# Rows of node numbers in three score stages: copied to all partitions by the transfer in place of a TensorE product

### What does this kernel compute?

```python
# layer 0, eight heads
scores = jnp.einsum('ehd,ehd->eh', k[src], q[dst]) * COEF
...
# layer 2, four heads, both directions of each edge; ek, eq are cos(log(t + 1) * w + b)
k = jnp.concatenate([Kn, ek], axis=1).reshape(-1, H, DK)
q = jnp.concatenate([Qn, eq], axis=1).reshape(-1, H, DK)
att = jnp.einsum('ehd,ed->eh', k, q.sum(axis=1)) / SQRT_DK
...
att, v = edge_msgs(K[row], Q[col], V[row], e1, e2)
att_i, v_i = edge_msgs(K[col], Q[row], V[col], e2, e1)
```

### Which lines change?

The row of 512 slot numbers is loaded with a source that is repeated for each partition, so that it lands in all 128 partitions of SBUF (`every`, four buffers). The product with ones, its two PSUM buffers and its semaphores go. VectorE's comparison waits for the transfer and reads SBUF, and the next row's load waits for the comparison (`hot`) in place of the product (`spread`). The timed stages' part:

```diff
@@ -2381,7 +2366,7 @@
         slot = ph.sb("slot", [P, ST + R * U, PW])
         logt = ph.sb("logt", [P, ST, 3])
         wt, bt = ph.sb("wt", [P, TD]), ph.sb("bt", [P, TD])
-        lo_row = ph.sb("lo_row", [1, R, U * P])
+        every = ph.sb("every", [P, R, U * P])
         hotT = ph.sb("hotT", [P, R, U, P])
         idx = ph.sb("idx", [P, R, U], I32)
         vk = ph.sb("vk", [P, R, U, 2 * PROJ + TD])
@@ -2390,8 +2375,6 @@
         q_time = ph.sb("q_time", [P, R, U, DK])
         prod = ph.sb("prod", [P, 2, U, W])
         q = [ph.ps(f"q{u}", [P, U, P]) for u in range(R)]
-        every = [ph.ps(f"every{u}", [P, U * P]) for u in range(2)]
-        spread = ph.sems("spread", R)
         loaded, prepared, logged, released = ph.sem("loaded"), ph.sem("prepared"), ph.sem("logged"), ph.sem("rel")
         row_in, picked, hot = ph.sems("row_in", R), ph.sems("picked", R), ph.sems("hot", R)
         gathered, asked, mult = ph.gather_sems(R), ph.sems("asked", R), ph.sems("mult", R)
@@ -2404,7 +2387,7 @@
         @block.sync
         def _(sp):
             def fetch_row(start, u):
-                sp.dma_start(lo_row[:, u, :], lo_rows[ds(start, U * P)].unsqueeze(0)).then_inc(row_in[u], 16)
+                sp.dma_start(every[:, u, :], lo_rows[ds(start, U * P)].partition_broadcast(P)).then_inc(row_in[u], 16)
 
             def stream(n, u):
                 sp.wait_ge(gathered[u], (n + 1) * (16 * U))
@@ -2423,7 +2406,7 @@
             with nc.sync.Fori(0, last_round) as it:
                 for u in range(R):
 
-                    sp.wait_ge(spread[u], it + 1)
+                    sp.wait_ge(hot[u], it + 1)
                     fetch_row(it * (R * U * P) + (R + u) * (U * P), u)
                     stream(it, u)
             for u in range(R):
@@ -2495,9 +2478,9 @@
             V = nc.vector
 
             def make_hot(n, u):
-                dve.wait_ge(spread[u], n + 1)
+                dve.wait_ge(row_in[u], n * 16 + 16)
                 dve.wait_ge(asked[u], n)
-                V.tensor_scalar(hotT[:, u, :, :].rearrange("p a b -> p (a b)"), every[u % 2][:],
+                V.tensor_scalar(hotT[:, u, :, :].rearrange("p a b -> p (a b)"), every[:, u, :],
                                 c["iota_p"][:], None, ALU.is_equal).then_inc(hot[u], 1)
 
             def turns_scaled(n, u):
@@ -2575,19 +2558,8 @@
 
         @block.tensor
         def _(pe):
-            def spread_row(n, u, free=True):
-
-                pe.wait_ge(row_in[u], n * 16 + 16)
-                if free:
-
-                    pe.wait_ge(hot[(u + 2) % R], n + u // 2)
-                nc.tensor.matmul(every[u % 2][:], c["ones"][0:1, :], lo_row[:, u, :], start=True, stop=True
-                                 ).then_inc(spread[u], 1)
-
-            def ask(n, u, following=None):
-
-                if following:
-                    spread_row(*following)
+            def ask(n, u):
+
                 nb = load_blocks(nc.tensor, blocks, n * R + u)
                 pe.wait_ge(hot[u], n + 1)
                 pe.wait_ge(mult[u], n)
@@ -2599,13 +2571,11 @@
                                             start=False, stop=(j == U - 1))
                 last.then_inc(asked[u], 1)
 
-            for u in range(2):
-                spread_row(0, u, free=False)
             with nc.tensor.Fori(0, last_round) as it:
                 for u in range(R):
-                    ask(it, u, (it + (u + 2) // R, (u + 2) % R))
+                    ask(it, u)
             for u in range(R):
-                ask(last_round, u, (last_round, u + 2) if u + 2 < R else None)
+                ask(last_round, u)
 
 
 def fold_direction(nc, name, agg, both, first):
```

More of the change, by code:

```diff
@@ L791, in make_hot @@
             def make_hot(n, u):
-                dve.wait_ge(spread[u], n + 1)
+                dve.wait_ge(row_in[u], n * 16 + 16)
                 dve.wait_ge(asked[u], n)
-                nc.vector.tensor_scalar(hotT[:, u, :, :].rearrange("p a b -> p (a b)"), every[u % 2][:],
+                nc.vector.tensor_scalar(hotT[:, u, :, :].rearrange("p a b -> p (a b)"), every[:, u, :],
                                         c["iota_p"][:], None, ALU.is_equal).then_inc(hot[u], 1)
```

### Where does the old version spend its time?

One profiled execution on the slowest core, in us unless ns is written; L12 is line 12 of the kernel. 1 busy time (PEld: TensorE's weight loads), 2 busy tenths in 40 slices (PEclk: granted clock), 3 DMA queues, 4 the chain that ended last, 5 costly groups with the idle time before them and its releaser, 6 DMA issues. The chain is left out here.

```text
span 8137.0 us, 102127 instructions
## 1 busy us (share of the span) xinstructions
PE 5403.6 (66%) x18740; PEld 3710.8 (46%) x18741; DVE 4579.2 (56%) x12696; ACT 1415.7 (17%) x3344; POOL 3889.0 (48%) x3709
## 2 busy tenths in 40 slices
PE   6555555885869975567551846985879673778555
PEld 4444442442547754355431623553645452445333
DVE  8777773776642136643557223875678754423555
ACT  0111110001312210001000201443334341111000
POOL 0777771773720017732771013774767554010774
PEclk9999998676989987778775976555955587567777
DMA  1111112996620014421331046885688756200333
GB/s 57 52 52 52 51 45 93 319 321 184 220 81 0 0 48 116 116 72 53 104 105 33 11 137 207 254 254 151 214 258 256 204 188 208 78 23 27 105 105 76
DMA packets 653208, 1003.16 MB, mean 123 GB/s; under 512 B 200083, under 2 KB 482836, under 8 KB 650972
## 3 DMA queue, kind: packets, MB, share of 16 engines
q1 hardware_dynamic: 476430, 547.45, 20.6%
q0 software_dynamic: 176720, 455.10, 19.8%
HBM read 758.66 MB, written 243.58 MB: 123 GB/s over the span
## 5 line engine op out<-in xcount | busy, mean ns | idle before, releaser
L480 POOL DMA_INDIRECT slots<-sort_ring,sort_rows x784 | 810.1, 1033 | 426.4 <-issue 220.7
L2445 POOL DMA_INDIRECT timed_vk<-vk_table,timed_idx x832 | 818.5, 984 | 306.6 <-issue 214.4
L1592 PE MATMUL mean_out<-mean_row,mean_hot 128*128 128x256 f32 x1664 | 609.6, 531 | 515.2 <-DVE agg L1568 206.9
L1532 POOL DMA_INDIRECT mean_row<-node_table,mean_idx x416 | 404.2, 972 | 863.2 <-ACT mean_idx L1510 737.0
L1069 POOL TENSOR_TENSOR values_msg<-values_v,scores 128x896 f32<-128x896 f32 (+1 forms) x312 | 549.9, 1763 | 458.8 <-DMA values_v<-v_stream 275.7
L1592 PEld LDWEIGHTS mean_out<-mean_row,mean_hot 128*128 128x128 f32 x1664 | 419.7, 264 | 704.5 <-DVE agg L1568 480.7
L1105 PE MATMUL values_out<-values_msg,values_hot 128*128 128x260 f32 (+1 forms) x2496 | 637.3, 399 | 124.1 <-DVE odd L1091 63.2
L467 PE MATMUL sort_look<-sort_count,sort_turn_hi 25*128 25x128 f32 x1568 | 367.3, 424 | 503.3 <-ACT sort_turn_hi L431 266.1
L1532 POOL DMA_INDIRECT weighted_row<-node_table,weighted_idx x416 | 393.8, 947 | 486.2 <-ACT weighted_idx L1510 359.8
L1105 PEld LDWEIGHTS values_out<-values_msg,values_hot 128*128 128x128 f32 x2496 | 452.1, 191 | 309.0 <-DVE odd L1091 206.0
L467 PEld LDWEIGHTS sort_look<-sort_count,sort_turn_hi 25*128 25x128 f32 x1568 | 341.2, 325 | 527.1 <-DVE sort_count L364 288.9
(11 more groups left out here) (458 smaller groups left out, 10340.8 us busy)
## 6 DMA issues: line engine op xcount, KB each, us to landing
values_v<-v_stream SPq DMA_DIRECT2D x312, 512.0 KB, 3.8
v_stream<-timed_vk SPq DMA_DIRECT2D x208, 384.0 KB, 4.2
v_stream<-score_kv SPq DMA_DIRECT2D x104, 512.0 KB, 4.9
v_stream<-timed_emb SPq DMA_DIRECT2D x208, 128.0 KB, 3.3
sort_row<-in_dst_r_dram SPq DMA_DIRECT2D x49, 512.0 KB
sort_row<-in_src_r_dram SPq DMA_DIRECT2D x49, 512.0 KB
hot<-hot_table SPq DMA_DIRECT2D x2, 6656.0 KB, 23.5
timed_vk<-vk_table,timed_idx POOLq DMA_INDIRECT x832, 4.1
```

The costliest lines, as they stand in the source:

```text
L480: pool.indirect_dma_start(out=slots[k], out_offset=bass.IndirectOffsetOnAxis(ap=rows[k][:, j:j + 1].bitcast(U32), axis=0), in_=ring[k][:, ...
L1532: pool.indirect_dma_start(out=row[:, u, j, :], out_offset=None, in_=table, in_offset=bass.IndirectOffsetOnAxis(ap=idx[:, u, j:j + 1].bitca ...
L1592: last = nc.tensor.matmul(out[u % 2][:, j, 0:D], hot[:, u, j, :], row[:, u, j, :], start=True, stop=True)
L2445: pool.indirect_dma_start(out=vk[:, u, j, 0:2 * PROJ], out_offset=None, in_=vk_table, in_offset=bass.IndirectOffsetOnAxis(ap=idx[:, u, j:j ...
```

### What were the times without the change?

| | us |
|---|---|
| median of 3 runs (lowest, highest) | 8165.21 (8162.41, 8186.15) |
| the profiled execution | 8138.7 |
| its span | 8137.0 |
| PE busy in it | 5403.6 (66%) |
| DVE busy | 4579.2 (56%) |
| POOL busy | 3889.0 (48%) |
| products that spread the rows, timed stages (416 passes) | 430.0 |
| the comparison after them (x208), median of one | 0.745 |

### Did it help?

The kernel needs nearly the same time, 0.34% more.

| | us |
|---|---|
| before, median of 20 runs (lowest, highest) | 8169.85 (8134.27, 8204.18) |
| changed, median of 20 runs (lowest, highest) | 8196.00 (8175.02, 8214.05) |
| ratio, 95% interval | 1.0034 (1.0021 to 1.0047) |
| the changed kernel's profiled execution, span | 8173.3 |

What follows compares the result with a forecast made beforehand. The prediction took the DMA engines as the limit, in the timed stages once TensorE was freed. Score stage 86 us plus timed stages 48 to 81 made 134 to 167 us longer: 8,310 us, range 8,235 to 8,370.

Steps and rivals of the forecast that it cites:

- What bounds the score stage: Attention scores, 104 units, about 534 us: the 16 DMA engines, 97% busy, set the pace at one unit per 5.13 us.
- The copies take 12.9 engine-us a unit: Each 2 KB row landing 128 times, 256 KB per unit, costs 12.9 engine-us, priced like 128 gathered rows.
- 0.83 us a unit: Score stage: 12.9 engine-us added to 79.6 per unit, at 97% DMA share, lengthens each unit by 0.83 us.
- The term of 86 us: Score stage: 0.83 us more per unit, times 104 units, makes it about 86 us longer.
- Timed stages: Two passes, 208 units: TensorE needs 2.6 us, DMA engines bind at 5.34 to 5.5 against 5.11; 48 to 81 us longer.
- TensorE is not what the score stage waits for, so nothing is given back: Score stage: removing the TensorE product saves no time, since the transfers set the pace.
- The rival that I had named: Cheap copies, score stage unchanged, timed units at 4.67 us: 92 us back, near 8,073 us; faster by over 0.3% had 0.07.
- The comparison reads SBUF; it binds nothing: VectorE's comparison now reads SBUF and was forecast to limit nothing; no time was assigned to it.
- Slower, 0.87: Whole kernel: chance 0.87 that the change makes it slower by over 0.3%.
- the lowest term of the sum, 48 us: Low end of the timed stages' forecast loss: 0.23 us more per unit, times 208 units.

### Why was the prediction wrong?

The main cause of what was measured: in all three score stages GpSimd sets the pace, by issuing four gathers (transfers of 128 rows each) per unit, of 0.95 us each with 0.30 us between them, 5.0 of the 5.1 us that a unit takes. The change touches neither number, so neither the added transfers nor the removed TensorE products weigh much: the kernel went from 8169.85 to 8196.00 us, where I had forecast 8,310. Halving the bytes of every gather in the changed kernel moved its time by 13 us, no more than noise, where the DMA engines as the limit would have given 425 us less; one more GpSimd instruction of 0.34 us per unit cost 86 us.

- **What bounds the score stage: the DMA engines, since they are 97% busy.** This step failed: that share showed transfers under way and not a limit. With the copies the DMA engines moved 360 GB/s in place of 320 at a share of 1.02, at nearly the same pace of units. GpSimd shows 76% busy, but its gaps are not free time: before, 381.1 us of busy time and 119.1 us of gaps after its own gathers fill 500.2 of 500 us. I read the busy share and never added the gaps.
- **The copies take 12.9 engine-us a unit.** Right: 12.2, by the hardware queue's share. The step from there to 0.83 us a unit failed with the bound, since the gathers' queue shrank from 51.6 to 45.7 engine-us a unit for the same bytes. The term of 86 us measured 16 us: from the slots' load to the softmax's first copy the stage took 558.0 us before and 574.0 after.
- **Timed stages: TensorE is freed, then the DMA engines bind at 5.34 to 5.5 us a unit, 48 to 81 us in all.** Failed in the same way. That TensorE is freed was right; the limit was GpSimd before and after. TensorE's busy time fell from 412 to 228 us in 450, and the unit grew from 5.13 us (4 x 450 / 351) to 5.16 (4 x 450 / 349). The two timed passes, with softmax and sums, grew by 8 and 11 us, 19 where 48 to 81 were forecast.
- **TensorE is not what the score stage waits for, so nothing is given back.** Right, and right of the timed stages too: the products removed without any copies made the kernel 34 us slower than before, not faster. The rival that I had named, cheap copies and 92 us given back by the products, falls with that.
- **The comparison reads SBUF; it binds nothing.** Half wrong. The comparison falls from 745 to 479 ns, and it now holds off GpSimd's gathers that start under it: 18 of 28 in the score stage, where it held none of 45 while it read PSUM.
- **Slower, 0.87.** The direction held: 26 us, 1.0034 with an interval from 1.0021. It is a good deal smaller than the lowest term of the sum, 48 us. That the direction came out right was luck as far as the mechanism goes, since the loss does not come from DMA engines that are full.

Where the loss lies is shown for one execution of each kernel, and why it divides as it does is shown only in part. GpSimd's chain of gathers grew by 26.4 us in the three stages, of the 36.3 us by which the two executions differ: 15.2 in gathers held off by VectorE, most of it in the score stage, and 11.3 in gaps. Of the gaps 10.4 us are one stop at the start of each timed pass, where GpSimd waits for the first store to land (3.2 us before, 8.0 and 8.9 after); it is as long with the copies alone, and it is shorter without copies (3.3 and 5.7) and with half the bytes of each gather (4.0 and 5.7), so it goes with copies and whole gathers together. The copies alone, with product and comparison as before, cost 27 us and showed it in gaps (30.6 us more, 18.6 of them in the score stage as waits for late stores); the products and copies both gone cost 34 us and showed it in held gathers (32.8 us more). So each half of the change has a price of its own and the two do not add, and that this is because each moves the point at which VectorE's instructions meet GpSimd's is argued. How much is the comparison itself (2.4 us of holding in the score stage, 3.6 in the timed ones) and how much is that point moving was not separated by a run; that the point alone can move it that far is shown, since with half the bytes of every gather and nothing else changed in these stages but a fill ahead of them the held time went from 60.3 to 77.9 us.

The Trainium skill, page "SBUF — State Buffer", section "Who interferes with whom", says that GpSimd shares a port pair with VectorE and is blocked while VectorE runs a `tensor_scalar` in a two-port mode, and that a VectorE instruction with two inputs in SBUF contends with a GpSimd instruction that reads SBUF. The trace agrees: in the score stage 18 of 28 gathers are long under the comparison that reads SBUF, 59 of 76 under VectorE's marking of nodes, which has two SBUF inputs, and none of 45 under the comparison that read PSUM; a gather reads its row numbers from SBUF. The Trainium skill, page "VectorE: DVE Perf Modes", section "Why PSUM operands drop a tier", says that an operand in PSUM keeps 32-bit work at the plain rate. The 745 ns from PSUM and 479 ns from SBUF agree.

### What carries over to other kernels?

Add an engine's busy time and the gaps behind its own instructions before calling it idle: here an issuer of many small gathers was full at 76% busy. A DMA share near 1 said here that transfers were under way, not that no more would fit; ask what happens to the pace if bytes are added or taken, and look for the engine whose instructions and gaps add up to the unit's time. Before moving an operand from PSUM to SBUF for VectorE, see whether GpSimd paces the stage.

### What did the hardware show that I had not expected?

The share of the DMA engines was 0.97 at 320 GB/s and 1.02 at 360, in the same stage and with the same gathers; the gathers' own packets took less engine time once the copies ran beside them, 45.7 engine-us a unit in place of 51.6. A gather of 128 rows costs GpSimd a median of 946 ns at 2 KB a row and at 1 KB. One that was held off by VectorE's marking of nodes ended a median of 0.82 us after VectorE did, whenever it had started (59 of them in the changed kernel's score stage). TensorE's granted clock in the timed stages stayed at 0.50 (1.2 GHz) whether it was busy 412 or 228 us of 450.
